# A mixture-of-experts layer: other places for the shared expert's products, the last weights and the waits of the gathers

## What was changed

In the choice VectorE does `hidden(0)` and `hidden(1)` behind the choice and `hidden(2)` and `hidden(3)` ahead of the fourth comparison; TensorE does the last two `gate_up` behind the count of places, and counts the tokens of tile i + 2 behind the shared expert's product of tile i, with tiles 0 and 1 ahead of all. In the experts SP waits for the third fetch before it loads the last weights. A dropped pick gets slot 0 (its weight is 0 as before), and POOL no longer clears `picked`. In the gathering there is one semaphore a tile, and `LAG` is 2.

```diff
@@ route, TensorE
-            for n in range(KT * CHUNKS):
+            for n in range(2):
                 gate_up(n)
 
             pe.wait_ge(chosen_done, 1)
...
             last.then_inc(placed, 1)
+            for n in range(2, KT * CHUNKS):
+                gate_up(n)
+            pe.wait_ge(sigmoid_done, 1)
+
+            def count(i):
+                pe.wait_ge(which_done, i + 1)
+                for q in range(EXPERTS // 2):
+                    last = pe.matmul(listed[:, q, :], which[i % 3][:, 2 * q:2 * q + 2, :].rearrange("p a c -> p (a c)"),
+                                     token_of[:, :, i], start=(i == 0 and q == 0), stop=(i == TILES - 1),
+                                     skip_group_check=True)
+                last.then_inc(counted, 1)
+
+            count(0)
+            count(1)
             pe.wait_ge(hid_done, KT * CHUNKS)
-            pe.wait_ge(sigmoid_done, 1)
             for i in range(TILES):
...
                 last.then_inc(downed, 1)
-                pe.wait_ge(which_done, i + 1)
-                for q in range(EXPERTS // 2):
-                    last = pe.matmul(listed[:, q, :], ...
-                last.then_inc(counted, 1)
+                if i + 2 < TILES:
+                    count(i + 2)
@@ route, VectorE
-            for n in range(2):
-                hidden(n)
...
-            for n in range(2, KT * CHUNKS):
+            for n in range(2):
                 hidden(n)
             dve.wait_ge(placed, 1)
...
             for i in range(TILES):
+                if i == 3:
+                    for n in range(2, KT * CHUNKS):
+                        hidden(n)
                 if i >= 3:
                     dve.wait_ge(counted, i - 2)
@@ experts, SP
+            sp.wait_ge(rows_loaded[2], 16)
             for n in range(13, PAIRS):
                 sp.dma_start(wexp[n], A["l0_wexp"][n]).then_inc(loaded[3], 16)
@@ experts, VectorE
-                    after(dve.tensor_scalar(late[:], pos4[:], float(CAP), DROPPED, ALU.is_ge, ALU.mult))
-                    after(dve.tensor_tensor(idx[:], slot[:].rearrange("p t k -> p (t k)"), late[:].rearrange("p t k -> p (t k)"), ALU.add))
+                    after(dve.tensor_scalar(early[:], pos4[:], float(CAP), None, ALU.is_lt))
+                    after(dve.tensor_tensor(idx[:], slot[:].rearrange("p t k -> p (t k)"), early[:].rearrange("p t k -> p (t k)"), ALU.mult))
...
                 if n == 8:
-                    after(dve.tensor_scalar(early[:], pos4[:], float(CAP), None, ALU.is_lt))
@@ experts, POOL
-                if 6 <= q < 14:
-                    pool.wait_ge(downed, 5)
-                    pool.memset(picked[:, 4 * (q - 6):4 * (q - 6) + 4, :], 0.0).then_inc(cleared, 1)
-            pool.wait_ge(cleared, 8)
@@ combine
-        gathered = [core.sem(f"gathered{i}", ctx) for i in range(TILES // 2)]
+        gathered = [core.sem(f"gathered{i}", ctx) for i in range(TILES)]
...
-        LAG = 4
+        LAG = 2
...
-                                            bounds_check=SLOTS - 1, oob_is_err=False).then_inc(gathered[i // 2], 16)
+                                            bounds_check=SLOTS - 1, oob_is_err=False).then_inc(gathered[i], 16)
...
-                if i % 2 == 0:
-                    dve.wait_ge(gathered[i // 2], 2 * 16 * TOP)
+                dve.wait_ge(gathered[i], 16 * TOP)
```

More of the change, by code:

```diff
@@ L1018, in _ @@
                 last.then_inc(downed, 1)
-                pe.wait_ge(which_done, i + 1)
-                for q in range(EXPERTS // 2):
-                    last = pe.matmul(listed[:, q, :], which[i % 3][:, 2 * q:2 * q + 2, :].rearrange("p a c -> p (a c)"),
-                                     token_of[:, :, i], start=(i == 0 and q == 0), stop=(i == TILES - 1),
-                                     skip_group_check=True)
-                last.then_inc(counted, 1)
+                if i + 2 < TILES:
+                    count(i + 2)
         @block.scalar
@@ L1129, in experts @@
         prod = carve(core.arena, (TILES * TOP, EXPERTS))[0].rearrange("p (t k) e -> p t k e", k=TOP)
-        s4, pos4, late, early, slot = [core.sb("pick_" + name, [P, TILES, TOP], F32, ctx)
-                                       for name in ("weight", "place", "late", "early", "slot")]
+        s4, pos4, early, slot = [core.sb("pick_" + name, [P, TILES, TOP], F32, ctx)
+                                       for name in ("weight", "place", "early", "slot")]
         den = core.sb("den", [P, TILES], F32, ctx)
@@ L1144, in experts @@
         stored = [core.sem(f"e_stored{r}", ctx) for r in range(4)]
-        cleared = core.sem("cleared", ctx)
         core.finished += [turned, bt_kept, upped, silued, hid_done, hid_turned, ht_kept, downed]
```

## What the kernel has to compute

```python
x = x + gb * _L0_ffn_ref(h, ...)          # h = layernorm(x) * (1 + cb) + sb
# in it, for n = 1024 tokens, E = 32, K = 4, H = 256, F = 128, CAP = 64:
topk_idx, topk_w = _gate(x, gate_w, gate_bias)     # 2 of 4 groups, then 4 experts of these
pos = (jnp.cumsum(oh, axis=0) * oh).sum(-1) - 1    # place of each pick in its expert's list
keep = pos < CAP
buf = zeros((E, CAP, H)).at[flat_e, where(keep, pos, CAP)].set(x_rep, mode='drop')
h = silu(einsum('ech,ehf->ecf', buf, w1)) * einsum('ech,ehf->ecf', buf, w3)
ob = einsum('ecf,efh->ech', h, w2)
y = where(keep[:, None], ob[flat_e, minimum(slot, CAP - 1)], 0.0)
out = (y.reshape(n, K, H) * topk_w[:, :, None]).sum(1)
shared = silu(x @ shared_gate) * (x @ shared_up) @ shared_down
return out + shared
```

## Where the time went without the edit

| | |
|---|---|
| median of 3 runs | 1547.88 us (1545.81 to 1548.67) |
| the profiled execution's own time | 1548.29 us |
| its span, first to last instruction | 1546.6 us |
| mean granted TensorE clock | 0.933 of 2.4 GHz |
| busy: TensorE products / its weight loads | 1343.6 us (87%) / 1116.6 us (72%) |
| busy: VectorE / ScalarE / POOL | 1029.9 (67%) / 776.1 (50%) / 271.8 us (18%) |
| the choice, the experts, the gathering | 525.6 to 570.4, 570.4 to 619.5, 619.5 to 679.5 us |

### Its profile

The page is one execution under the profiler, slowest core; times in us unless marked ns, Lnnn a source line. Parts: engine busy times, 40 slices in busy tenths (PEclk is TensorE's granted clock), DMA queues, the critical chain, the costliest instruction groups (busy, mean ns, idle before and its releaser), DMA issues. The chain is left out here.

```text
span 1546.6 us, 24984 instructions
## 1 busy us (share of the span) xinstructions
PE 1343.6 (87%) x8756; PEld 1116.6 (72%) x8756; DVE 1029.9 (67%) x2252; ACT 776.1 (50%) x1852; POOL 271.8 (18%) x434
## 2 busy tenths in 40 slices
PE   5999999999999768249999999999899899899426
PEld 4899998998998534227888888888676466688115
DVE  4567767767767575557778777877734388543784
ACT  3556656656655414036666666666532355521611
POOL 2211111111110116744212212221200000000000
PEclk9999999999999789559999999999989999899758
DMA  5000000000000362120000000001110200000000
GB/s 201 15 15 15 15 15 15 15 15 15 8 1 23 138 258 91 38 74 25 8 8 18 9 25 8 1 2 62 42 62 1 92 1 2 15 0 0 28 0 28
DMA packets 15642, 54.22 MB, mean 35 GB/s; under 512 B 3045, under 2 KB 5773, under 8 KB 14368
## 3 DMA queue, kind: packets, MB, share of 16 engines
q1 hardware_dynamic: 12448, 46.91, 8.7%
q0 software_dynamic: 3072, 5.72, 1.2%
HBM read 51.10 MB, written 4.19 MB: 36 GB/s over the span
## 5 line engine op out<-in xcount | busy, mean ns | idle before, releaser
L530 PE MATMUL acc<-pt,v 128*128 128x256 f32 (+1 forms) x960 | 140.7, 288 | 1.7 <-DVE att L789 1.7
L500 PE MATMUL acc<-k,q 128*128 128x512 f32 (+3 forms) x576 | 124.6, 343 | 0.0
L647 ACT ACTIVATE pt<-acc 128x512 fp32r<-128x512 f32 (+1 forms) x192 | 87.2, 489 | 72.3 <-PE acc L513 70.4
L530 PEld LDWEIGHTS acc<-pt,v 128*128 128x128 f32 x960 | 121.7, 190 | 2.1 <-DVE att L789 2.1
L181 ACT ACTIVATE ht<-acc,modc 128x128 f32<-128x128 f32 x128 | 49.0, 454 | 139.7 <-PE acc L171 138.8
L1716 ACT ACTIVATE wmod<-acc,nmax 128x128 f32<-128x128 f32 (+5 forms) x96 | 69.2, 722 | 95.5 <-DVE nmax L1889 95.5
L635 ACT ACTIVATE ht<-acc,nmax 128x128 f32<-128x128 f32 (+7 forms) x128 | 95.1, 743 | 38.4 <-DVE nmax L767 35.6
L156 POOL TENSOR_TENSOR rstd<-veps,half_neg 128x1 f32<-128x1 f32 x64 | 36.4, 569 | 432.1 <-DVE veps L150 431.9
L480 PE MATMUL acc<-h_part,qk_part 128*128 128x512 f32 x384 | 103.0, 405 | 4.9 <-DVE h_part L805 4.9
L500 PEld LDWEIGHTS acc<-k,q 128*128 128x128 f32 x576 | 96.3, 189 | 12.7
L777 DVE TENSOR_TENSOR pt<-acc,pt 128x512 fp32r<-128x512 f32 (+1 forms) x192 | 99.4, 545 | 8.3 <-ACT pt L647 8.3
(11 more groups left out here) (406 smaller groups left out, 3267.1 us busy)
## 6 DMA issues: line engine op xcount, KB each, us to landing
wmod<-in_wmod SPq DMA_DIRECT2D x4, 1536.0 KB, 6.7
wexp<-in_l_wexp SPq DMA_DIRECT2D x8, 768.0 KB, 20.4
arena<-in_l_wo SPq DMA_DIRECT2D x2, 2048.0 KB, 11.6
picked<-in_l_wexp SPq DMA_DIRECT2D x5, 768.0 KB, 12.8
early<-in_l_wqk SPq DMA_DIRECT2D x14, 257.0 KB, 2.7
arena<-in_arena SPq DMA_DIRECT2D x1, 3072.0 KB, 12.5
arena<-in_arena SPq DMA_DIRECT2D x1, 2310.0 KB, 8.1
wlast<-in_l_wexp SPq DMA_DIRECT2D x3, 768.0 KB, 6.0
```

Of the source, the lines that this page charges most:

```text
L500: pe.matmul(S[u % 2][:, c:e], q[b][mq][:, i * P:i * P + P], k[b][mk][:, c:e], start=(mq + mk == 0), stop=(mq == 1 and e < n))
L530: last = pe.matmul(V[:, at:], v[h % 3][mv][:, j, :], pt[d % 2][mp][:, j, at:], start=(j + mv + mp == 0), stop=(mv == 1 and j == 2 * a + 1))
L647: act.activation(pt[d % 2][0][:, 4 * c:4 * c + m, u % 2 * P:u % 2 * P + P], T[at % 2][:, 0:m * P].rearrange("p (t d) -> p t d", t=m), ACT. ...
```

## Expected

In each of layer 0's three expert blocks, the engine arriving last was taken as the bound: VectorE in choice, TensorE awaiting rows, work behind the last gather. Gains 1.4 + 3.5 + 4.0 = 8.9 us, 1548.29 to 1539.4; range 1535.5 to 1544.5.

## Timing with the edit

Run time stayed within half a per cent, down by 0.37%.

The kernel with the change takes 1542.34 us (median of 6 runs, 1541.11 to 1543.26), the kernel before beside it 1548.2 (6 runs, 1545.81 to 1549.72): a ratio of 0.9963 (95% interval 0.9952 to 0.9973), faster by 5.9 us. The profiled execution took 1541.58 us, its span is 1539.9.

What follows compares the result with a forecast made beforehand.

Steps and rivals of the forecast that it cites:

- part 1: Choice block: 3.53 us of waiting leave VectorE's chain, but only 1.4 us are gained; bounds 3.5 and a loss of 0.5.
- part 2: Experts block: the first three fetches run without the loads beside them, a gain of 3.5 us; bounds 3.8 and 0.7.
- part 3: Gathering block: one wait a tile leaves less work at the end, 4.0 us gained; bounds 4.7 and 2.9.
- the tail: End of the choice: two shared-expert products (1.11 us each) and a 0.38 us copy behind the last count end the block.
- covered, with 0.5 us to spare: Choice block: the last two gate/up groups end early enough that VectorE does not wait at hidden(2) and hidden(3).
- Rival (a): TensorE's clock falls at its new wait in the choice, VectorE waits 2.3 us, 1541.7 us in all; chance 0.2.
- Rival (c): Choice block: the last products, with the clock at half, eat the whole first gain, 1541.3 us in all; chance 0.12.
- The first term: Experts block: the first fetch lands in 3.0 us in place of 6.8, gaining up to 3.8, taken as 3.5.
- Rival (b): Experts block: the loads stop the later fetches, 2.8 us of the gain lost, 1542.2 us in all; chance 0.12.
- the bound by the fourth fetch: Experts block: a fourth fetch slowed to 6.8 us loses 0.8, one waiting for all loads 2.8; lower bound 0.7.
- +0.4 at most at the end: Gathering block: with dropped picks moved, the last gather lands in at most 3.0 us instead of 2.64.
- rival (d): Gathering block: dropped picks reading one row lengthen landings, POOL stands at roots from 3.9 us on, kernel slower; chance 0.04.

Runs made afterwards that it cites:

- e8: Changed kernel with the shared expert's last products ahead of the count of tile 7; choice block 42.16 us against 44.03, median 1540.2 us.
- e9: Changed kernel with two unused products filling TensorE's wait for the choice; choice block 42.90 us against 44.03, median 1540.2 us.
- e1: Changed kernel with dropped picks reading spread rows, same bytes moved, instead of row 0; gathering block 58.08 us against 58.03, median 1542.73 us.
- e2: Changed kernel with dropped picks out of bounds again and POOL's eight clearings back; gathering block 56.87 us against 58.03, median 1541.56 us.
- e11: e1 with VectorE's shared-expert additions of all tiles ahead of the first wait for a gather; gathering block 56.54 us, median 1541.79 us.
- e3: Changed kernel with every pick gathering slot 0; gathering block 64.22 us against 58.03, 1549.56 us in one run.
- e4: Changed kernel with one semaphore for two tiles and LAG 4 again, as before; gathering block 61.20 us against 58.03, median 1545.33 us.
- e5: Changed kernel without SP's wait for the third fetch ahead of the last loads; experts block 48.50 us against 46.18, median 1545.19 us.
- e6: Changed kernel with SP's wait on the eighth fetch instead of the third; experts block 45.43 us against 46.18, median 1541.31 us.

## Review

### Why the prediction was right, and where it was wrong

The verdict was right (faster), and 1542.34 lies in the range, but 2.9 us above the forecast. Against the sum of 8.9 the blocks gave 5.78: 0.5 us are missing in part 1, 0.6 in part 2, 2.0 in part 3. (The range's lower end is 1535.9 by the prediction's own terms, 1536.3 less 0.4, and not 1535.5; nothing hangs on it.)

**Part 1, 1.4 predicted, 0.87 measured.** Right: the two waits left VectorE's chain, TensorE's wait was 1.98 (1.8 predicted), and the tail was late next: ScalarE's last copy ended 1.8 us behind `tokens`; e8 took the tail away and gained 1.9. Missed: "covered, with 0.5 us to spare". Rival (a) came, at less than half its price: the clock was low for 3.4 us from 544.9 on and not for the whole of the two groups, which cost 8.58 - 7.03 = 1.55 and left `hidden(3)` waiting 1.04 in place of 2.3. e9 shows that the idle wait is the cause, and with the clock falling in ten of ten executions the chance of 0.2 was too low. The Trainium skill ("TensorE: Matmul & The Clock Gate", Part 1) has the throttled state as the default that activity releases. The trace agrees (0.50 in 546 to 548, and 1.00 there with the wait filled). Rival (c), the tail at half clock, is real as well: in the profiled executions of e1, e2 and e11, whose choice is that of the changed kernel, the clock fell at 563.1 to 563.2, the last two products took 3.76 us in place of 1.97, and the choice took 45.5, longer than before. In the five others with that choice (after, e3, e4, e5, e6) it took 43.87 to 44.13. So 0.77 to 1.03 is what five of eight executions gained; the other three lost 0.6, and it was luck that the one profiled for the result was among the five.

**Part 2, 3.5 predicted, 2.94 measured.** The first term was nearly exact: the first transpose comes 3.76 us earlier behind its fetch, of at most 3.8. Rival (b) came in part: the fetch that met the loads held the fifth transpose, not the fourth, and for 0.83 us, not 2.8: 3.76 - 0.83 = 2.93. The step that failed is the bound by the fourth fetch; it was issued early enough (574.60), the next one was not. The Trainium skill ("DMA: Bandwidth & Descriptors", Queues, rings and completion order) lets each DMA engine go round between its queues packet by packet, by which the loads slow fetches and don't stop them. The trace agrees: a fetch issued at 577.23 landed 7.6 us later, at 584.8, ahead of the third load, which was issued before it, at 576.93, and took 10.2. That the clearings cost nothing was right: with them (e2) the experts take 46.25, without 46.18.

**Part 3, 4.0 predicted, 1.97 measured: the mis-sized term.** The two more roots cost 1.83 where 1.5 was taken, the work behind the last sum takes 6.47 where 6.5 was taken, and one wait a tile is right (e4). The step that failed is "+0.4 at most at the end" for the fuller last tile: the last landing is 4.55 and not 2.64, so 1.9. The prediction saw the mechanism, but put it into rival (d), which it let decide only from a landing of 3.9 on, at 0.04. The end, where each microsecond counts once, pays already below that. The argument against it, that the experts' fetches land in 3.0 with free slots reading one row, didn't carry over. The likely reason is the count: by the bytes of its packets the gathering before moved 1473 of 4096 picks, so of the 2048 fetched slots 575 are free, 36 of a fetch's 128 rows on average. In the last tile only 48 of 512 picks are kept, so that there 116 of a gather's 128 rows are the one row. No run varied the count in the fetches. Rival (d)'s sum comes out near where its condition is met: for e3's landings, 5.0 to 5.4 in the middle, taken as 5.2, and 5.43 at the end, 4 x (5.2 - 3.9) + (5.4 - 2.6) = 8.0 us over the forecast's 56.0; the block took 64.22, 8.2 over. In part that is luck: with a `LAG` of 2 six roots stand ahead of gathers, not four, and POOL's waits were 2.50 at the first and 0.59 to 1.04 at the next four, 5.7 together, not 1.3 at each of four.

### What to carry to other kernels

A padding index that points at one valid row isn't free: count how many descriptors of a gather will read that row, and compare its landing with one that reads spread rows or moves nothing. When a consumer no longer waits for two things together, look at the last of them alone: the end is set by its landing, not by the average. When a wait gets shorter, look at what the freed engine then runs beside: in e1 POOL's issues took back what the landing had given. And where an engine's new wait comes ahead of dense products, price it twice, once as the wait and once as the clock behind it; harmless products in the wait can be cheaper than the clock.

### What the runs showed of the hardware

- Gathers of 128 rows land in 2.8 to 3.0 us when rows are spread, in 4.9 to 5.4 when all read one row (medians of the four stretches, e1 and e3).
- A pick that is out of bounds saves landing (2.5 us in the last stretches of e2), but not POOL's time: an issue that no VectorE step holds up takes 0.99 to 1.05 us, in e2 as in e1, where all picks are moved.
- POOL's issue of a gather is held up by a VectorE step with two SBUF operands that runs as it begins, and ends 0.87 to 0.93 us after that step (118 issues over 1.06 us in 14 traces); beside the statistics, with one operand, 25 issues took 1.00 to 1.01. A step that had begun less than 0.1 us before often held up nothing (1.00 us at 635.62 of the kernel after). The Trainium skill ("SBUF — State Buffer", SBUF: two separate sides) has VectorE and GpSimd share a pair of SBUF ports as an exclusive lock, which a VectorE operation with two SBUF inputs can hold. The traces agree in that the issue waits for the step's end; no run here shows a lock itself.
